# Moving the set-up of an adjacency build from before a gather pass to beside its first groups

**Profile.** One profiled execution on the slowest core, in us unless ns is written; L12 is line 12 of the kernel. 1 busy time (PEld: TensorE's weight loads), 2 busy tenths in 40 slices (PEclk: granted clock), 3 DMA queues, 4 the chain that ended last, 5 costly groups with the idle time before them and its releaser, 6 DMA issues. The chain is left out here.

```text
span 8068.2 us, 101857 instructions
## 1 busy us (share of the span) xinstructions
PE 5034.2 (62%) x25982; PEld 3328.6 (41%) x25982; DVE 5112.3 (63%) x17152; ACT 2002.5 (25%) x3703; POOL 4890.6 (61%) x5045
## 2 busy tenths in 40 slices
PE   5565556666557777699999872542673533655532
PEld 3444443333334444444444442542543533434532
DVE  7787567777769999700010495853697843787844
ACT  6666654343326666600000000000100000000000
POOL 6777747777657777500000377777677776777774
PEclk7777777777778888799999756665656756556756
DMA  6555557777525555588888523321233321234321
GB/s 178 165 154 154 155 154 206 201 199 198 150 68 202 207 204 202 192 305 290 280 290 291 166 86 114 118 65 37 70 117 106 117 55 40 77 114 124 94 53 32
DMA packets 728900, 1216.85 MB, mean 151 GB/s; under 512 B 109340, under 2 KB 547085, under 8 KB 714832
## 3 DMA queue, kind: packets, MB, share of 16 engines
q1 hardware_dynamic: 552716, 847.76, 31.3%
q0 software_dynamic: 161120, 311.32, 14.9%
q10 hardware_dynamic: 14688, 53.48, 1.7%
HBM read 865.31 MB, written 346.85 MB: 150 GB/s over the span
## 5 line engine op out<-in xcount | busy, mean ns | idle before, releaser
L1014 POOL DMA_INDIRECT RO<-table,src_t x2346 | 2244.3, 957 | 1991.4 <-DMA table<-H 1241.2
L973 POOL DMA_INDIRECT RO<-table,src_t x2346 | 2302.8, 982 | 976.4 <-issue 743.3
L1971 DVE TENSOR_TENSOR acc<-acc,PS 128x128 f32 x3910 | 1091.7, 279 | 1125.9 <-PE PS L1573 746.1
L1573 PE MATMUL PS<-RO 128*128 128x128 f32 x3060 | 687.6, 415 | 1140.7 <-DMA RO<-table,src_t 1103.8
L1573 PEld LDWEIGHTS PS<-RO 128*128 128x128 f32 x3060 | 635.4, 316 | 1186.4 <-DMA RO<-table,src_t 1153.0
L2187 DVE TENSOR_SCALAR RO<-PS,loc_t,shared 128x128 f32<-128x128 f32 x2346 | 940.1, 402 | 0.7
L1493 PE MATMUL PS<-RO 128*128 128x128 f32 x3128 | 614.8, 378 | 358.6 <-DMA RO<-table,src_t 344.2
L1493 PEld LDWEIGHTS PS<-RO 128*128 128x128 f32 x3128 | 591.4, 288 | 443.6 <-DMA RO<-table,src_t 418.7
L1139 ACT ACTIVATE H<-PS 128x392 f32<-128x392 f32 x784 | 392.0, 500 | 465.4 <-PE PS L1473 455.8
L1279 ACT ACTIVATE small<-small 128x49 f32<-128x49 f32 x3 | 0.7, 245 | 2013.1 <-DVE small L2433 2013.1
L1646 PEld LDWEIGHTS PS<-als_bf,RO 128*128 128x128 bf16 x7056 | 308.2, 119 | 426.8 <-DVE RO L2369 269.9
(11 more groups left out here) (399 smaller groups left out, 8837.6 us busy)
## 6 DMA issues: line engine op xcount, KB each, us to landing
GT<-adjacency SPq DMA_DIRECT2D x126, 1792.0 KB, 7.2
adjacency<-H SPq DMA_DIRECT2D x98, 1568.0 KB
RO<-adjacency SPq DMA_DIRECT2D x42, 1792.0 KB, 7.2
RO<-table,src_t POOLq DMA_INDIRECT x4692, 3.2
staged<-RO ACTq DMA_DIRECT2D x102, 512.0 KB
H<-staged SPq DMA_DIRECT2D x102, 512.0 KB, 3.6
soft_rows<-shared SPq DMA_DIRECT2D x196, 256.0 KB, 2.4
H<-soft_rows SPq DMA_DIRECT2D x98, 512.0 KB, 3.9
```

The lines of the kernel that those rows point to most:

```text
L973: pool.indirect_dma_start(rows[:, h * HT + j, :], None, table[k % 2], at(src_t[:, t:t + 1]))\
L1014: pool.indirect_dma_start(rows[:, g % 2 * HT + j, :], None, table[k % 2], at(src_t[:, t:t + 1]))\
L1573: last = mm(PS[:, o:o + D], block[:, j * D:(j + 1) * D], onehot[:, h * HT + j, :], start=True, stop=True)
L1971: tt(at, at, window_at(k, c, j), ALU.add).then_inc(added[h], 1 if j < n - 1 else HT - n + 1)
```

**Old kernel.**

| what | us |
|---|---|
| median of 3 runs (8070.13 to 8087.78) | 8080.41 |
| the profiled execution's own time | 8070.13 |
| its span | 8068.2 |
| VectorE busy | 5112.3 (63%) |
| GpSimd busy | 4890.6 (61%) |
| TensorE busy, matmul | 5034.2 (62%) |
| L973, the gathers of k=0 to 4, 2,346 of them, mean | 0.982 |
| L1971, the adds into `acc`, 3,910 of them, mean | 0.279 |
| L1938, the add that takes a chunk of 4 product tiles | 0.69 |
| L2087 and L2088, the masks of k=2, means | 0.261 and 0.33 |

**Computes.**

```python
# k=1, the end of it
agg = jax.ops.segment_prod(msg, dst, num_segments=n_nodes)
x = x + ssp(agg @ W3 + b3)
h = jnp.maximum(_layernorm(x, axis=-1), 0.0)
# k=2, 3, 4
def _sage_layer(x, src, dst, Wl, Wr, bias, n_nodes):
    msg_sum = jax.ops.segment_sum(x[src], dst, num_segments=n_nodes)
    cnt = jax.ops.segment_sum(jnp.ones((src.shape[0], 1), x.dtype), dst, num_segments=n_nodes)
    mean = msg_sum / jnp.maximum(cnt, 1.0)
    return mean @ Wl + x @ Wr + bias
```

**Modification.** The root product of k=2 is no longer computed ahead of group 0: two chunks of it go beside each of the groups 0 to 7, through one bank of PSUM for the turned rows and one for the products, instead of two and two. `edge_keys`, `step_constants` and `take_rises` leave k=1: the keys are made in group 0, the constants in group 1, and the rises of keys and of low digits are turned and taken in groups 1 and 2. The tables are then made in groups 2 to 7 instead of 0 to 5, and the steps begin with group 9 instead of group 7. The load of `dst_tiles` goes from before the product pass of k=1 to the start of k=2. Some buffers change their place.

```diff
-STEP_FROM = 7
+PLAN_FROM = 2
+STEP_FROM = 9
-RISES_TURNED = 5
-RISES_TAKEN = 4
+TILES_TURNED = 4
+TILES_COPIED = 3
...
             if k == 2:
-                at = 1536 + c % 2 * 512
+                at = 1536
...
             if k == 2:
-                at = 2560 + c % 2 * 512
+                at = 2048
...
+        def chunks_beside(c):
+
+            return range(max(0, 2 * c), min(NCH, 2 * c + 2))
...
         def slack(k):
-            return 0 if k in (0, 3, 4) else 1
+            return 0 if k in (0, 2, 3, 4) else 1
...
-        lo_part = shared[0:TB, 3 * NB * P // 2:4 * NB * P // 2].bitcast(BF16)
-        step_window = shared[:, 2 * NB * P:2 * NB * P + PW]
+        lo_part = G[0:TB, ACCW - D - NB * P // 2:ACCW - D].bitcast(BF16)
+        step_window = shared[:, 2 * ET:2 * ET + PW]
...
+                if k == 2:
+                    sp.dma_start(key_t.bitcast(I32), dst_tiles).then_inc(slabs_moved, 16)
...
-                    sp.dma_start(key_t.bitcast(I32), dst_tiles).then_inc(slabs_moved, 16)
...
                 if p < PLANS:
+                    pe.wait_ge(tiles_copied, TILES_COPIED + 2)
...
-            def turn_rises():
+            def turn_rises(n):
                 pe.wait_ge(tile_parts, 3)
-                for to, rise in ((key_rise_ps, key_t), (lo_rise_ps, slo_t)):
-                    for b in range(NB):
-                        last = tr(to[:, b * P:(b + 1) * P], rise[:, b * TB:(b + 1) * TB], ident[:])
+                pe.wait_ge(tiles_copied, TILES_COPIED + n)
+                for b in range(NB):
+                    last = tr(rise_ps[:, b * P:(b + 1) * P], (key_rise, lo_rise)[n][:, b * TB:(b + 1) * TB], ident[:])
                 last.then_inc(tiles_turned, 1)
...
-                    if k == 0 and 1 <= c <= NCH:
+                    if k == 2:
+                        for m in chunks_beside(c - 1):
+                            multiply_rows(k, m)
+                        for m in chunks_beside(c):
+                            turn_rows(k, m)
+                    elif 1 <= c <= NCH:
                         multiply_rows(k, c - 1)
...
                     if k == 2:
-                        if c == 0:
-                            pe.wait_ge(p_done, (k + 1) * NCH)
-                        if c < ALL_PLANS:
-                            count_tiles(c)
+                        if 1 <= c <= 2:
+                            turn_rises(c - 1)
+                        if 0 <= c - PLAN_FROM < ALL_PLANS:
+                            count_tiles(c - PLAN_FROM)
...
-                if k in GAT or k == 2:
+                if k in GAT:
                     rows_product(k)
...
-                    turn_rises()
-                    pe.wait_ge(tiles_copied, RISES_TAKEN)
                     rows_product(1)
...
-            def plan(p):
+            def plan(c):
+
+                if c == 0:
+                    edge_keys()
+                if c == 1:
+                    step_constants()
+                if 1 <= c <= 2:
+                    take_rises(c - 1)
+                p = c - PLAN_FROM
...
-                for c in range(NCH):
-                    take_product(2, c)
...
                     if c + 2 < NG:
                         make_onehot(2, c + 2)
+                    for m in chunks_beside(c - 1):
+                        take_product(2, m)
                     plan(c)
...
                     product_pass()
-                    edge_keys()
-                    step_constants()
-                    take_rises()
                     product_layer()
```

More of the change, by code:

```diff
@@ L440, in build @@
         done_row = G[0:1, 3 * (STEPS + 1):3 * (STEPS + 1) + WINDOWS].bitcast(I32)
+        key_rise, lo_rise = scan_tmp(G, 4), scan_tmp(G, 5)
         first_key, first_lo = cols[:, FIRST_KEY:FIRST_KEY + 1], cols[:, FIRST_KEY + 1:FIRST_KEY + 2]
@@ L453, in build @@
         key_ps, lo_ps = PS[:, 5 * 512:6 * 512], PS[:, 6 * 512:7 * 512]
-        key_rise_ps, lo_rise_ps = (PS[0:TB, q * 1024:q * 1024 + NB * P] for q in range(2))
+        rise_ps = PS[0:TB, 5 * 512:5 * 512 + NB * P]
         counted_ps = PS[:, 7 * 512:8 * 512]
@@ L2015, in edge_keys, with take_rises @@
                 step(copy(slo_t, digit.bitcast(I32)))
-                for x, start in ((key_t, first_key), (slo_t, first_lo)):
+                for x, start, rise in ((key_t, first_key, key_rise), (slo_t, first_lo, lo_rise)):
                     step(copy(start, x[:, 0:1]))
[L2018 to L2029, removed]
+                    step(memset(rise[:, ET - 1:ET], 0.0))
+                    last = tt(rise[:, 0:ET - 1], x[:, 1:ET], x[:, 0:ET - 1], ALU.subtract)
+                    if x is key_t:
+                        step(last)
+                step(last, tile_parts)
+            def take_rises(n):
+                v.wait_ge(tiles_turned, TILES_TURNED + n + 1)
+                if n == 0:
+                    step(copy(rise_rows, rise_ps))
+                    step(copy(key_parts[0], rise_rows))
+                    step(tt(rise_rows, rise_rows, key_parts[0], ALU.subtract))
+                    step(copy(key_parts[1], rise_rows))
+                    step(tt(rise_rows, rise_rows, key_parts[1], ALU.subtract))
+                    step(copy(key_parts[2], rise_rows), tiles_copied)
+                else:
+                    step(copy(lo_part, rise_ps), tiles_copied)
             def step_constants():
@@ L2079, in plan @@
                     plan_evacuations(p - 1)
-                if p < ALL_PLANS:
+                if 0 <= p < ALL_PLANS:
                     compare_tiles(p)
```

**Outcome.** Change in run time: +0.55%.

The changed kernel takes 8126.4 us (median of 5 runs, 8125.9 to 8131.12) against 8083.54 us before in the same comparison: 1.0055 times as long, 95% interval 1.0042 to 1.0067, some 43 us slower. The direction was the forecast one; the size was not: 8126.4 us lies above the range of 8082 to 8120.

A forecast was written before the change was run, and what follows sets the result against it. It took a TensorE-VectorE chain to bound k=2's first groups, then VectorE or gathers the build. A 38 us later start less 7 to 22 us gave about +25 us: 8104 us, range 8082 to 8120.

The forecast's parts named there:

- Work was taken from a free slot: End of k=1: 18 us of VectorE work hides behind GpSimd's gathers of product rows; taking it away gives back nothing.
- Group 0 starts 9 us earlier: Start of k=2: group 0 no longer waits for the root product, multiplied near 2269 instead of 2278.
- The first comparison 26.5 us later: First groups of k=2: keys, constants, rises and two added groups put the first comparison done at 2313 instead of 2287.
- 2.9 us a pair: Planning groups of k=2: a pair of product chunks costs VectorE two takes of 0.69 us and a wait for the second product.
- 12 was forecast: Planning groups of k=2: the eleven product chunks standing there cost 12 us in all.
- 46.1 us instead of 38: Opening of k=2's build: the first step starts about 38 us later, at 2425, with two more groups finished.
- Two groups fewer in the build give back 7 to 22 us: Build of k=2, 89 groups instead of 91: saves 7.4 us if VectorE bounds it, 21.7 us if the gathers do.
- the +25 us of the sum: Whole kernel: between +31 us if VectorE bounds the build and +17 us if gathers do.
- Its strongest way there: Build of k=2: product chunks hide wholly under adds and counts, gathers pace it; +5 us, 8085 us. Chance of faster 0.08.

**Why the prediction was right in direction and too small.**

**The main cause.** Layer k=2 builds an adjacency in 1,567 steps beside its gather pass, and the layer behind it needs the last step. The change makes the first step 46.1 us later (131.4 to 177.5 us from the start of k=2) and the build keeps its length (1002.9 us before, 1005.0 after). The kernel is 43 us slower. Three parts make up the 46.1 us, each read from a kernel that has only some of them. The product beside the groups, alone: 13.5 us. The tables and steps two groups later on top of it: 15.8 us more. The keys, constants and rises in groups 0 to 2 instead of in k=1 on top of both: 16.7 us more, with whatever the moved load of `dst_tiles` and the moved buffers cost. The same three kernels took some 8, 30 and 43 us longer than before by their medians. The other order gives the same picture with sizes some 3 us apart: with the product put back ahead of group 0 in the changed kernel, the first step is 29.5 us late and the kernel 27 us slower, so the product is worth 16.6 us there. The late start of the steps alone, in the kernel before, is worth 16.7 us, which leaves 12.8 us for the moved VectorE work.

**Work was taken from a free slot: right.** The forecast was that 18 us of VectorE work at the end of k=1 hid behind the gathers of product rows. From the first of those gathers to the start of k=2 it is 90.75 us with the work and 90.1 without. The first 7.3 us of the work hid behind something else, GpSimd's wait for the stored product rows (24.59 us with the work, 24.77 without). In its new place the same work delays the first step by 16.7 us, or 12.8 in the other order.

**Group 0 starts 9 us earlier: right, and lost again.** It is multiplied at 14.1 us from the start of k=2 instead of 23.1, as forecast. But TensorE comes to it out of 24.39 us of idleness, and its 16 matmuls take 3.78 us; behind the root product they took 1.95 us. The granted clock of those stretches is in the windows of after and before (the column before the last two):

```profile
2272.00:2276.40 4.40, 3.77 (x17) 3.77 (x18) 0.00 (x0) 0.00 (x0) 3.18 (x5) 0.50 0.18 46
```

```profile
2278.03:2280.00 1.97, 1.95 (x18) 1.76 (x16) 0.76 (x2) 0.00 (x0) 0.00 (x0) 1.00 0.11 33
```

0.50 is 1.2 GHz and 1.00 is 2.4 GHz. The Trainium skill, page "TensorE: Matmul & The Clock Gate", section "What's actually happening", names these two states, 1.2 GHz when idle and 2.4 GHz when busy; this trace agrees. The prediction took the fast duration for the group behind the idle stretch, 1.8 us too little.

**The first comparison 26.5 us later: the term was mis-sized, it is 32.6 us** (first count at 64.5 us from the start of k=2 instead of 31.9). Besides the slow group 0, a pair of product chunks was priced too low. Two chunks go beside each group, through one PSUM bank: VectorE takes the first, TensorE then multiplies the second into the same bank, and VectorE waits for it. The prediction put 2.9 us a pair, two takes of 0.69 us and so a wait of 1.5. In the changed kernel it is 3.6 us, with a wait of 2.23, in five of the six pairs, and 2.7 us, with a wait of 1.33, in one. A slow pair and the fast one, TensorE's second product and then VectorE's second take:

```profile
2340.81 2.05 PE L1346 MATMUL PS<-mats,mid 128*128 128x128 f32 x8 [4.35 <-DVE GT L1949]
2342.89 0.69 DVE L1949 TENSOR_TENSOR GT<-PS,vecs 128x512 f32<-128x512 f32 x1 [2.23 <-PE PS L1346]
...
2365.74 1.14 PE L1346 MATMUL PS<-mats,mid 128*128 128x128 f32 x8 [4.35 <-DVE GT L1949]
2366.92 0.69 DVE L1949 TENSOR_TENSOR GT<-PS,vecs 128x512 f32<-128x512 f32 x1 [1.33 <-PE PS L1346]
```

The granted clock was 0.50 in the first of the two products and 0.93 in the second, and 0.50 in the other four slow ones. TensorE's 4.35 us of idleness ahead of each ended with VectorE's first take, so VectorE has to wait because of the one bank (two banks beside the groups were not tried), and the slow clock makes that wait longer than was forecast, as it made group 0's multiplication longer. Also, the low digits' rises wait 3.52 us behind a chain that the forecast left out: take a product, turn a chunk, have ScalarE copy it out of the one bank, turn the next, and only then turn the rises. From the first count to the first step it is 13.4 us more than before (113.0 against 99.6), where 12 was forecast. That 12 does not follow from the prediction's own count: eleven chunks at 2.9 us a pair are 16 us, and the nine of them that come behind the first count are 13. Together the delay is 46.1 us instead of 38.

**Two groups fewer in the build give back 7 to 22 us: wrong, they gave back nothing.** This is the larger miss. The forecast reasoned that groups passed before the first step are groups that the build need not carry: at least their adds and one-hots, 7.4 us of VectorE in all, and all of their 10.8 us each if gathers set the pace. It took VectorE as 95% busy from one stretch of 100 us; over the whole build it was 91%, with 86.6 us of waiting for TensorE. With only the start of the steps moved from group 7 to group 9 in the kernel before, the first step came 16.7 us later, the build took 1008.7 us instead of 1002.9, and the kernel was 18 us slower. In four kernels with 89 groups in the build it took 1005.0 to 1008.7 us, in two with 91 it took 999.8 and 1002.9. Each of these lengths comes from one profiled execution, but the two sets do not overlap. So the gathers do not pace the build, and VectorE does not simply bound it either. VectorE's 7.4 us less of work in the changed kernel turned into 10.8 us more of waiting for TensorE's multiplication of the group (86.6 to 97.4 us). That wait is 84.4 and 86.6 us in the two kernels with 91 groups and 96.4 to 101.3 us in the four with 89. A larger step shows that the credit is partial and not zero: with thirteen groups taken out, VectorE was busy for 39.3 us less and the build was 26.4 us shorter. What makes the wait grow was not isolated, and the cause stays open. The program's order suggests it: the same steps on fewer groups put more of them between two multiplications on TensorE, while VectorE bridges the wait with a one-hot and a lead of six masks, whatever their number. The trace of before does not bear this out within one build: VectorE waited 0.69 us on the mean for a group with 18 steps ahead of it and 1.05 us for one with 17.

The two misses add: 8 us more delay, and some 14 us of credit at its middle that did not come, turn the +25 us of the sum into +47; the medians say 43.

**The other side.** The forecast gave 8 chances in 100 to faster and 24 to no difference. Its strongest way there was that the product chunks hide wholly under adds and counts and that the gathers pace the build. With the product interleaved alone, the kernel was 3 to 18 us slower and the first step 13.5 us later, so the chunks do not hide; and the gathers did not pace the build, as shown above.

The Trainium skill, page "Perfetto Trace Analysis", section "Optimization Strategy", says that a kernel whose most-contended engine changes over time may gain by interleaving its regimes. Here interleaving cost 43 us. The work went beside groups in which VectorE and TensorE take turns, and it made the turns longer, with the waits of 2.23 and 3.52 us above among them.

**What to carry to other kernels.**

Before moving work beside a loop, look at what is beside it now: here the slot in which the engine would have waited for gathers anyway was free (0.7 us for 18 us of work), and the same work cost 13 to 17 us in iterations in which two engines wait for each other. When a long stage starts later, do not credit it with the work that was done before it began, unless the engine that carries this work really bounds the stage: here an engine 91% busy gave back nothing for two iterations, and 26.4 of 39.3 us for thirteen. Look up the granted clock before pricing TensorE's work that stands between waits: here 16 matmuls took 3.78 us instead of 1.95, and 8 took 2.05 instead of 1.14.

**What the runs showed of the hardware that was not expected.**

TensorE's 16 matmuls of a group took 3.78 us twice at the start of k=2, at a granted clock of 0.50, after 24.39 us of idleness and again after 4.65 us. Between the two the clock had risen: four transposes that took 1.06 us at 2276.20 took 0.63 us at 2278.04, at a granted clock of 0.95, and TensorE was idle after them.

```profile
2278.04 0.63 PE L1333 MATMUL PS<-ident,H 128*128 128x128 f32 x4 [0.78 <-ACT mid L1055]
...
2283.32 3.78 PE L1501 MATMUL PS<-RO 128*128 128x128 f32 x16 [4.65 <-DMA RO<-table,src_t]
```

The third group, multiplied at 2300.32 behind some 5 us of transposes and products, took 1.95 us at a granted clock of 1.00. So in these groups the clock rose behind TensorE's work, partly when the engine was about to stop, and was low again when the next work came. The product that followed the next idle stretch, of 10.46 us, ran at 0.50 once more and took 2.05 us.
